# Expert groups of 2, 2, 4, 4 and 4 batches, and 65 unread products in TensorE's early waits

**Trace summary.** One profiled execution on the slowest core, in us unless ns is written; L12 is line 12 of the kernel. 1 busy time (PEld: TensorE's weight loads), 2 busy tenths in 40 slices (PEclk: granted clock), 3 DMA queues, 4 the chain that ended last, 5 costly groups with the idle time before them and its releaser, 6 DMA issues.

```text
span 383.3 us, 6456 instructions
## 1 busy us (share of the span) xinstructions
PE 346.9 (91%) x1808; PEld 288.2 (75%) x1808; DVE 266.0 (69%) x744; ACT 273.3 (71%) x578; POOL 242.9 (63%) x263
## 2 busy tenths in 40 slices
PE   1866786988999999999998999999999999999994
PEld 1634575876889888878887888878887787787883
DVE  7989899676566989479864798669874284448213
ACT  1443575442569788888787898777978894998992
POOL 3675754433346867677755857766678752798882
PEclk9988696556579999999999999999999998999998
DMA  6747475470204220140042300034100410000000
GB/s 202 183 118 172 129 183 131 116 172 14 52 2 102 58 58 3 41 110 0 8 83 86 74 2 1 8 103 118 52 1 2 133 38 0 1 29 0 2 0 27
DMA packets 32788, 25.05 MB, mean 65 GB/s; under 512 B 23057, under 2 KB 27377, under 8 KB 32754
## 3 DMA queue, kind: packets, MB, share of 16 engines
q1 hardware_dynamic: 32754, 24.64, 25.1%
HBM read 18.22 MB, written 6.41 MB: 64 GB/s over the span
## 4 chain that ended last, share of the span: by engine, by line
PE 76%; DVE 11%; issue 4%; ACT 4%; DMA 3%; SPq 1%; POOL 0%; DVEq 0%; ACTq 0%
PE bank_z L1275 8%; PE bank_y L1290 8%; PE bank_z L1276 7%; PE bank_z L1277 7%; PE bank_y L1291 7%; PE bank_y L1292 7%; PE bank_o L1231 6%; PE bank_m L1214 5%; PE bank_m L1303 3%; PE bank_s L1205 2%; PE bank_m L1158 2%; PE bank_o L1235 2%; PE bank_m L1159 2%; PE bank_m L1185 2%; PE bank_m L1149 1%
## 5 line engine op out<-in xcount | busy, mean ns | idle before, releaser
L601 POOL TENSOR_TENSOR hid_lo<-hid,hid_hi 128x512 fp32r<-128x512 f32 x128 | 165.5, 1300 | 67.8 <-ACT hid L798 65.9
L794 ACT ACTIVATE hid_hi<-bank_z,pk 128x512 fp32r<-128x512 f32 x128 | 88.6, 692 | 20.8 <-PE bank_z L1277 13.6
L798 ACT ACTIVATE hid<-bank_z,pk 128x512 f32<-128x512 f32 x128 | 88.5, 691 | 0.0
L1122 DVE SCALAR_TENSOR_TENSOR resid<-bank_m,gates,resid 128x128 f32<-128x128 f32 x128 | 36.0, 343 | 33.8 <-PE bank_m L1303 33.5
L1275 PE MATMUL bank_z<-x_hi,w_lo 128*128 128x512 f32 x128 | 56.7, 443 | 0.1
L1290 PE MATMUL bank_y<-hid_hi,w_lo 128*128 128x512 f32 x128 | 55.5, 434 | 0.4 <-ACT yT L811 0.4
L1277 PE MATMUL bank_z<-x_hi,w_hi 128*128 128x512 f32 x128 | 51.7, 404 | 0.0
L1276 PE MATMUL bank_z<-x_lo,w_hi 128*128 128x512 f32 x128 | 51.6, 403 | 0.0
L1291 PE MATMUL bank_y<-hid_hi,w_hi 128*128 128x512 f32 x128 | 51.2, 400 | 0.0
L1292 PE MATMUL bank_y<-hid_lo,w_hi 128*128 128x512 f32 x128 | 51.0, 399 | 0.0
L1231 PEld LDWEIGHTS bank_o<-vbd,probT 128*128 128x128 f32 x256 | 38.5, 213 | 2.4 <-ACT probT L776 1.0
(11 more groups left out here) (123 smaller groups left out, 662.5 us busy)
## 6 DMA issues: line engine op xcount, KB each, us to landing
k_stack<-k_spill SPq DMA_DIRECT2D x16, 308.0 KB, 3.9
w_raw<-w SPq DMA_DIRECT2D x16, 256.0 KB, 2.9
q_stack<-q_spill SPq DMA_DIRECT2D x8, 384.0 KB, 3.9
k_stack<-k_spill SPq DMA_DIRECT2D x16, 154.0 KB, 3.9
q_spill<-q_parts SPq DMA_DIRECT2D x8, 256.0 KB, 2.1
k_spill<-k_parts SPq DMA_DIRECT2D x64, 19.2 KB, 1.6
resid<-x SPq DMA_DIRECT2D x8, 128.0 KB, 4.3
q_spill<-q_parts SPq DMA_DIRECT2D x8, 128.0 KB, 2.0
```

What stands on the lines that cost most here:

```text
L601: nc.gpsimd.tensor_tensor(hid_lo[:, i % HIDS, 0:n], hid[:, i % HS, 0:n], hid_hi[:, i % HIDS, 0:n].bitcast(F32), ALU.subtract).then_inc(hid ...
L794: nc.scalar.activation(hid_hi[:, i % HIDS, 0:n], z, ACT.Relu, bias=bias)
L798: nc.scalar.activation(hid[:, i % HS, 0:n], z, ACT.Relu, bias=bias).then_inc(hid_ready, 1)
L1122: ins = v.scalar_tensor_tensor(r, src[:, b * C:(b + 1) * C], gates[:, g % 2, b, e:e + 1], r, ALU.mult, ALU.add)
```

**Old kernel.**

| what | before |
|---|---|
| median of two runs | 382.23 us |
| the profiled execution's own time | 385.25 us |
| its span | 383.3 us |
| mean granted clock of TensorE | 0.912 |
| PE busy | 346.9 us (91%) |
| PE weight loads | 288.2 us (75%) |
| VectorE busy | 266.0 us (69%) |
| ScalarE busy | 273.3 us (71%) |
| GpSimd busy | 242.9 us (63%) |
| share of PE in the chain that ended last | 76% |

**Reference program.**

```python
x = x + attn(layernorm(x))        # key, value, receptance; scan over 128 tokens; out
x = x + xattn(layernorm(x), ctx)  # per head: softmax(q k^T * scale) v, then Wo
xt = layernorm(x).reshape(B * S, D)
gates = entmax_bisect(xt @ Wr + br)                       # over 8 experts
h = relu(einsum('td,edf->etf', xt, W1) + b1[:, None, :])  # F = 512
y = einsum('etf,efd->etd', h, W2) + b2[:, None, :]
x = x + einsum('td,te->td', y, gates)
```

**Change tried.** The four groups of four batches become five groups of 2, 2, 4, 4 and 4. A new kind of step, `warm`, multiplies the identity with the first 256 columns of the constants into `bank_y`; nothing reads the result, and the first `down` step writes the bank anew. Its 65 instances stand at places 0 to 135 of TensorE's list, 60 of them ahead of the first `hidden` step (place 122; 105 before) and all ahead of the first `down` step (place 136; 116 before). The places of all steps on all engines are new.

```diff
-SIZES = (4, 4, 4, 4)
+SIZES = (2, 2, 4, 4, 4)
...
+WARM = 65
...
+    if kind == "warm":
+        return [(kind, j) for j in range(WARM)]
...
     "tensor": {
-        "turn2": (54, 63, 79, 101, 147, 176, 210, 228, 289, 317, 368, 381, 448, 463, 525, 526),
-        "hidden": (105, 107, 109, 115, 118, 122, 125, 126, 132, 140, 148, 149, 154, 161, 163, 168, 169, 178, 183,
-        "down": (116, 117, 121, 124, 129, 135, 145, 146, 157, 158, 162, 166, 173, 177, 179, 181, 191, 199, 200, 202,
...
+        "warm": (0, 4, 5, 8, 11, 12, 13, 14, 15, 19, 20, 21, 22, 23, 28, 29, 30, 33, 34, 36, 37, 39, 40, 42, 43, 44,
+            46, 47, 48, 49, 50, 51, 52, 55, 56, 58, 60, 62, 63, 65, 66, 68, 69, 72, 75, 78, 79, 90, 92, 93, 97, 105,
+            107, 108, 111, 113, 115, 117, 118, 119, 124, 125, 126, 132, 135),
+        "turn2": (114, 116, 208, 210, 272, 300, 357, 367, 423, 472, 517, 532, 615, 643, 658, 665),
+        "hidden": (122, 123, 127, 130, 134, 137, 142, 146, 147, 148, 157, 164, 169, 170, 182, 185, 189, 193, 196,
+        "down": (136, 138, 141, 145, 150, 151, 154, 156, 165, 174, 181, 186, 190, 191, 194, 199, 202, 203, 206, 207,
...
+            def warm():
+
+                mm(bank_y[:, 0:2 * P], ident, pk[:, 0:2 * P], start=True, stop=True)
+
...
-                   "down": down, "gated": gated}
+                   "down": down, "gated": gated, "warm": lambda st: warm()}
```

More of the change, by code:

```diff
@@ L117 @@
     "sync": {
[L118 to L124, removed]
+        "replicate": (0, 1, 3, 12, 21, 22, 23, 38, 39, 45, 46, 58, 61, 67, 70, 71),
@@ L125 @@
+        "load": (2, 5, 6, 9, 13, 15, 17, 18, 19, 24, 25, 28, 31, 32, 33, 41),
+        "keys": (4, 7, 11, 29, 34, 35, 43, 49, 51, 55, 57, 63, 65, 72, 74, 80),
+        "stack": (8, 10, 20, 30, 36, 37, 44, 50, 52, 56, 59, 64, 66, 73, 75, 82),
+        "query": (14, 26, 40, 47, 53, 60, 68, 78),
+        "ask": (16, 27, 42, 48, 54, 62, 69, 79),
+        "store": (76, 77, 81, 83, 84),
     },
     "gpsimd": {
-        "stats0": (0, 1, 2, 3, 5, 7, 17, 20),
-        "exponent": (None, 4, None, None, None, 9, None, None, None, 18, None, None, None, 28, None, None, None, 37,
-            None, None, None, 63, None, None, None, 106, None, None, None, 132, None, None),
@@ L130 @@
[L130 to L134, removed]
[5 rows of a table removed]
-        "support": (47, 89, 126, 174),
+        "stats0": (0, 1, 2, 3, 6, 7, 16, 28),
+        "exponent": (None, 4, None, None, None, 9, None, None, None, 14, None, None, None, 21, None, None, None, 30,
+            None, None, None, 97, None, None, None, 119, None, None, None, 136, None, None),
@@ L141 @@
+        "denominator": (5, 15, 20, 29, 70, 109, 130, 148),
+        "split": (8, 10, 11, 13, 17, 18, 19, 23, 24, 26, 33, 42, 43, 50, 59, 73),
+        "stats1": (12, 22, 46, 63, 91, 126, 144, 157),
+        "stats2": (25, 27, 52, 55, 80, 88, 104, 105, 123, 137, 150, 156, 179, 187, 192, 195),
+        "hidden": (31, 32, 34, 35, 36, 37, 38, 39, 40, 41, 45, 47, 48, 49, 51, 53, 54, 56, 57, 58, 60, 61, 62, 64,
[7 rows of a table added]
+        "support": (44, 71, 115, 165, 207),
     },
     "scalar": {
-        "turn0": (0, 8, 17, 28, 95, 104, 272, 347),
@@ L144 @@
[L144 to L158, removed]
@@ L159 @@
-        "turn_heads": (60, 64, 86, 100, 135, 146, 183, 204, 252, 271, 314, 332, 389, 397, 455, 456),
-        "turn2": (65, 75, 89, 106, 144, 168, 197, 215, 264, 288, 330, 340, 396, 411, 457, 458),
-        "hidden": (112, 113, 114, 120, 121, 122, 129, 132, 141, 142, 145, 152, 153, 157, 158, 167, 170, 176, 179,
[6 rows of a table removed]
-        "down": (125, 126, 127, 128, 147, 148, 149, 150, 159, 160, 161, 162, 172, 173, 174, 175, 189, 190, 191, 192,
[6 rows of a table removed]
+        "turn0": (0, 8, 12, 30, 35, 39, 82, 340),
+        "key": (1, 13, 22, 33, 68, 234, 304, 346),
@@ new lines @@
+        "value": (2, 16, 17, 37, 81, 266, 312, 364),
+        "exp": (3, 4, 5, 6, 18, 19, 24, 27, 29, 31, 40, 41, 58, 62, 70, 73, 74, 115, 124, 153, 255, 260, 263, 267,
+            313, 325, 329, 339, 353, 356, 357, 359),
+        "receptance": (7, 21, 23, 34, 69, 271, 309, 358),
+        "split": (9, 15, 20, 26, 32, 36, 38, 43, 61, 65, 78, 96, 98, 123, 143, 154),
+        "keys": (10, 11, 14, 56, 75, 120, 121, 210, 218, 278, 282, 332, 363, 403, 416, 457),
+        "turn1": (25, 63, 134, 187, 238, 338, 391, 422),
@@ new lines @@
+        "query": (28, 66, 140, 198, 249, 341, 393, 445),
+        "scores": (42, 44, 45, 46, 51, 52, 55, 57, 83, 84, 95, 100, 103, 109, 111, 114, 165, 166, 170, 171, 179, 180,
+            185, 186, 223, 224, 231, 232, 237, 239, 250, 251, 283, 285, 293, 294, 305, 306, 316, 328, 361, 362, 375,
+            376, 384, 385, 390, 394, 414, 417, 430, 431, 440, 443, 451, 455, 471, 476, 479, 480, 492, 495, 501, 510),
+        "turn_probs": (47, 48, 49, 50, 53, 54, 59, 60, 88, 89, 101, 108, 112, 113, 116, 117, 168, 169, 176, 177, 182,
+            184, 195, 196, 229, 230, 235, 245, 246, 252, 254, 262, 286, 295, 296, 297, 315, 323, 324, 331, 370, 371,
+            378, 383, 388, 389, 392, 401, 419, 428, 439, 441, 446, 456, 460, 465, 481, 482, 490, 491, 498, 499, 518,
+            519),
@@ L175 @@
+        "turn_heads": (64, 67, 122, 125, 188, 209, 261, 268, 311, 345, 395, 409, 468, 496, 509, 522),
+        "turn2": (71, 72, 149, 150, 200, 220, 272, 280, 326, 373, 407, 418, 484, 508, 521, 523),
+        "hidden": (76, 77, 79, 80, 85, 86, 87, 90, 97, 99, 102, 110, 118, 119, 126, 131, 132, 133, 135, 141, 142,
[7 rows of a table added]
+        "down": (91, 92, 93, 94, 104, 105, 106, 107, 127, 128, 129, 130, 136, 137, 138, 139, 145, 146, 147, 148, 157,
[7 rows of a table added]
     },
     "tensor": {
-        "turn0": (0, 5, 10, 17, 84, 97, 300, 392),
@@ L178 @@
[L178 to L193, removed]
@@ L194 @@
-        "turn_heads": (46, 52, 73, 91, 130, 152, 195, 221, 275, 302, 349, 371, 435, 450, 519, 520),
-        "attended": (48, 53, 75, 92, 136, 155, 197, 223, 278, 305, 352, 375, 437, 453, 521, 522),
-        "turn2": (54, 63, 79, 101, 147, 176, 210, 228, 289, 317, 368, 381, 448, 463, 525, 526),
-        "hidden": (105, 107, 109, 115, 118, 122, 125, 126, 132, 140, 148, 149, 154, 161, 163, 168, 169, 178, 183,
[6 rows of a table removed]
-        "router": (108, 236, 387, 533),
-        "down": (116, 117, 121, 124, 129, 135, 145, 146, 157, 158, 162, 166, 173, 177, 179, 181, 191, 199, 200, 202,
[6 rows of a table removed]
@@ L212 @@
-        "gated": (141, 159, 180, 187, 206, 227, 251, 260, 281, 292, 314, 324, 350, 365, 379, 396, 415, 443, 457, 475,
-            476, 486, 508, 543, 550, 560, 570, 578, 588, 596, 599, 603),
+        "warm": (0, 4, 5, 8, 11, 12, 13, 14, 15, 19, 20, 21, 22, 23, 28, 29, 30, 33, 34, 36, 37, 39, 40, 42, 43, 44,
[3 rows of a table added]
+        "key": (2, 17, 31, 45, 110, 313, 393, 444),
+        "value": (3, 24, 25, 57, 131, 349, 408, 461),
+        "receptance": (6, 26, 32, 53, 112, 356, 401, 456),
+        "context": (9, 10, 18, 91, 120, 175, 176, 284, 295, 364, 371, 430, 462, 510, 527, 577),
@@ new lines @@
+        "mixed": (27, 71, 159, 205, 290, 418, 478, 521),
+        "turn1": (35, 98, 195, 257, 320, 433, 496, 539),
+        "query": (38, 104, 200, 268, 330, 439, 499, 564),
+        "scores": (61, 64, 67, 70, 74, 77, 83, 85, 128, 129, 139, 140, 149, 152, 158, 160, 223, 224, 229, 232, 234,
+            240, 245, 246, 298, 299, 304, 305, 311, 312, 318, 329, 361, 365, 370, 373, 391, 395, 398, 404, 457, 458,
+            466, 469, 473, 481, 486, 488, 520, 522, 530, 531, 542, 554, 560, 563, 592, 594, 597, 603, 604, 610, 621,
+            628),
@@ new lines @@
+        "turn_probs": (73, 76, 80, 81, 88, 89, 94, 96, 143, 144, 155, 161, 166, 168, 171, 173, 236, 237, 241, 242,
+            250, 251, 262, 264, 308, 309, 314, 324, 325, 334, 339, 344, 376, 380, 387, 389, 411, 419, 421, 429, 467,
+            468, 480, 484, 490, 493, 498, 506, 535, 544, 556, 557, 566, 574, 582, 584, 607, 611, 619, 620, 631, 633,
+            649, 651),
+        "probs_v": (82, 84, 86, 87, 95, 99, 100, 102, 153, 162, 163, 167, 172, 177, 178, 179, 239, 243, 244, 252,
+            259, 263, 275, 276, 321, 326, 333, 336, 341, 345, 346, 347, 382, 390, 396, 397, 428, 432, 434, 436, 483,
+            491, 492, 497, 503, 507, 508, 516, 547, 555, 562, 565, 585, 596, 599, 606, 616, 627, 630, 639, 654, 655,
+            656, 657),
@@ new lines @@
+        "turn_heads": (101, 106, 180, 184, 258, 282, 342, 351, 407, 446, 501, 524, 591, 626, 642, 659),
+        "attended": (103, 109, 183, 188, 261, 289, 348, 355, 410, 451, 504, 526, 602, 637, 647, 661),
+        "turn2": (114, 116, 208, 210, 272, 300, 357, 367, 423, 472, 517, 532, 615, 643, 658, 665),
+        "router": (121, 213, 374, 540, 671),
+        "hidden": (122, 123, 127, 130, 134, 137, 142, 146, 147, 148, 157, 164, 169, 170, 182, 185, 189, 193, 196,
[7 rows of a table added]
+        "down": (136, 138, 141, 145, 150, 151, 154, 156, 165, 174, 181, 186, 190, 191, 194, 199, 202, 203, 206, 207,
```

(59 more changed lines are left out.)

**Predicted.** TensorE was taken to bound the kernel from 110 us on. From 382.2 us, less 26 to be won, plus 3 for unread products, 5 for small groups and 7 for VectorE and attention, came 371 us, range 360 to 381.

**Outcome.** Faster: a run takes 4.0% less time than it did.

| | before | after |
|---|---|---|
| median | 386.28 us (10 runs) | 369.47 us (11 runs) |
| lowest to highest | 381.58 to 388.54 | 367.26 to 371.59 |
| ratio, 95% interval | | 0.9604 (0.9557 to 0.965) |
| profiled span | 383.3 us | 367.7 us |
| mean granted clock | 0.912 | 0.995 |

The changed kernel is 4.0% faster. Each ratio in this document compares executions in the faster of two states alone, and is not the quotient of the two medians beside it, which differs from it by up to 0.8 of a per cent (0.957 here).

The account below looks back on a forecast made before the run.

Parts of the forecast that it names:

- Where the time can be won: Before 110 us: only what TensorE gets done there can shorten the time, at most about 26 us; afterwards TensorE bounds.
- The clock: Before 110 us: some 14 us lost from 60 to 98, another 6 to 110; unread products should keep it near full.
- The price of the unread products: Mostly in waits from 20 to 60 us: 65 take 14 us at full clock, 28 at half; 3 us on the path.
- The small groups: Two groups of 2: 384 expert products of 256 columns replace 192 of 512; 0.13 us allowed each, 5 us in all.
- The early start: First expert product at 98.3 us, second batch turned at 78: expert work can fill TensorE some 20 us earlier.
- What is held back: Set against the 26 us: 3 for unread products, 5 for weight loads, 7 for VectorE and attention's data chain.
- The way to slower: Clock still 0.50 from 60 to 110 us, unread products cost 28, small groups 5: about 392 us; slower by over 2%: 0.11.

**Why the prediction was right, and where its terms were off.**

The main cause of the 4.0% is TensorE's granted clock before 110 us: over these 110 us it was 0.72 before and 1.00 after. It comes in two parts of about equal size, each known to about one per cent. The unread products hold the clock up, and taking them out shows it: without them, all else as changed, the kernel took 378.06 us instead of 369.47, with 0.50 from 50 to 70 us. The groups of two with the new orders give the other 2.0% (ratio 0.980, 0.970 to 0.990, without any unread product): the first expert product starts at 77.0 us instead of 98.3, and the clock is back at 0.97 in the window from 80 to 90 us instead of after 110 us. That this second part acts by the clock too is read from the accounts below and was not tested by itself. The first 110 us, before and after:

```profile
core 0: us, PE busy (x) PEld busy (x) DVE busy (x) ACT busy (x) POOL busy (x), PEclk, DMA share, GB/s
0.00:110.00 110.00, 81.66 (x344) 66.64 (x345) 87.98 (x255) 50.41 (x131) 54.09 (x87) 0.72 0.50 128
0.00:110.00 110.00, 98.48 (x626) 87.69 (x627) 98.73 (x293) 68.62 (x185) 73.69 (x114) 1.00 0.48 124
```

TensorE's time can be split for each profiled run. From the changed kernel (348.0 us busy, clock 0.995) less 28.2 us of unread products, the real work takes some 319.8 us at full clock, and 319.0 with groups of four. What a run is busy beyond that and its unread products is put down to the lower clock. These are estimates from each run's busy time and span, good to 2 or 3 us. A check on them: the clock can cost no more than its missing share of the span, which is 0.010 x 368.6 = 3.7 us with unread products of half width, where the table has 6.0, and 9.0 us where it has 10.5; in the changed kernel it is 1.8 us, where the table has none.

| kernel | span | unread | lost to the clock | idle | sum of the three |
|---|---|---|---|---|---|
| before | 383.3 | 0 | 27.9 | 36.4 | 64.3 |
| before, 43 unread in its waits | 375.0 | 18.6 | 10.5 | 26.9 | 56.0 |
| before, 65 unread spread | 399.4 | 28.2 | 17.7 | 34.5 | 80.4 |
| changed, none unread | 377.9 | 0 | 21.0 | 37.1 | 58.1 |
| changed, first 37 unread | 373.6 | 16.0 | 13.7 | 24.1 | 53.8 |
| changed, last 28 unread | 368.8 | 12.1 | 7.2 | 29.7 | 49.0 |
| changed, unread at half width | 368.6 | 14.3 | 6.0 | 28.5 | 48.8 |
| changed | 367.7 | 28.2 | 0 | 19.7 | 47.9 |

Point by point:

- **Where the time can be won.** The forecast said that TensorE bounds the kernel from 110 us on, so that only the time before counts. This held as far as idle time goes: from 110 to 340 us its idle time is 3.0 us of 230 before and 3.1 after.
- **The clock.** It was forecast to stay near full, and did (1.00 in every window up to 110 us). The most that could be won was put at 26 us, 20 of them clock loss between 60 and 110 us. The table has more: 27.9 us of clock loss for the whole run, since the clock was below full from 20 to 50 us as well (0.70 to 0.83), and 36.4 us of idle time, much of it before 60 us.
- **The price of the unread products was mis-sized by two.** The forecast took 14 us at full clock, 0.44 us for two. Those two are the two instructions of one fp32 product, and all 65 take 28.2 us. It mattered little for the end: with products of half the width, 14 us less work, the kernel took 368.66 us. At the same granted clock that kernel was some 2 us faster (an estimate: 368.48 to 370.44 us against 370.78 to 371.59 at 0.990 to 0.991), so the 3 us that the forecast allowed on the path were of the right order.
- **The small groups.** The forecast allowed 0.13 us for an expert product of 256 columns and 5 us in all. They start every 0.118 us against 0.232 us for 512 columns, so 384 x 0.118 - 192 x 0.232 = 0.8 us. More was added elsewhere: ScalarE's copy of a hidden tile takes 0.480 us for 256 columns and 0.690 us for 512, so its two copies rose from 177.1 to 193.6 us. From 98 to 110 us ScalarE was busy for 11.55 of 12 us and TensorE idle for 1.0, in waits that mostly ended with GpSimd's difference of two such copies (0.6 us) and a VectorE step (0.4 us). Whether ScalarE's extra work costs the end anything was not tested.
- **The early start.** It was put at some 20 us, from a second batch turned (its normalized tokens transposed) at 78 us. That row was the third batch; the second was turned at 65.85 us. The start moved by 32.6 us (65.7 against 98.3), mostly since the experts no longer wait for the fourth batch (95.93 us). Of this the two-batch groups with their orders account for 21.3 and the unread products for 11.3. It is not a gain by itself: mixing and attention of later batches are left for later. The 21.3 us went with a 5.4 us shorter span, which the table has as 6.9 us less clock loss, 0.7 us more idle time and 0.8 us more work. So the early expert work did not lessen idle time, as the forecast had it; by these accounts it brought the clock back sooner.
- **What is held back.** The forecast kept back 15 us of 26 and reached a gain of 2.9%; measured were 4.0%. That its 371 us lies so near to 369.47 is in part luck. In the table's terms the change won 27.9 us of clock loss and 16.7 us of idle time and spent 28.2 us on unread products and 0.8 us on small groups, 15.6 us in all. The forecast had less to win (26 us), less to pay, and 382.2 us to start from, where ten executions of the kernel before have a median of 386.28. At full clock the data chain ran faster too: the second batch was turned at 63.3 us, and at 74.9 us in the changed kernel without its unread products.
- **The way to slower** was that unread products cost 28 us and the clock stays low. In the changed kernel it did not happen. Much of it did in the kernel before with 65 of them spread by place: it took 401.02 us against 382.92, at 0.50 from 80 to 90 us.

What stays open: the 2.0% of the groups and orders was not divided between the size of the groups and the orders, and no kernel with groups of four in a new order was tried. So it isn't shown that small groups are needed at all.

**What to carry to other kernels.**

Where TensorE waits on another engine and a stretch of dense but small products follows, look at the granted clock of the stretch behind the wait. Here the kernels with 20 us of such work at 0.50 had spans 5.9 us (only the last 28 unread products left out) and 10.2 us (all left out) longer than the one at 1.00. Products that nobody reads can hold the clock, but where they stand and how many they are decides: in the kernel before, 43 of them in the waits gave 1.8%, and 65 spread by place cost 4.2%. In the changed kernel the last 28 of 65, ahead of and within the dense stretch, gave a ratio of 0.966 where all gave 0.960. Before pricing a product from a row, see whether it is one instruction or two.

**What the runs showed of the hardware.**

- A TensorE that is busy by the profile is not at full clock for that. Before, it was busy for 12.00 of 12 us from 98 to 110 us at 0.50; without the unread products 19.40 of 20 us from 50 to 70 us at 0.50, in products of 18 to 308 columns and transposes. In the other direction the clock was 1.00 from 20 to 30 us with 8.83 of 10 us busy when the unread products had half the width. The page "TensorE: Matmul & The Clock Gate" of the Trainium skill, in its Part 1 on the clock gate, says that the default state is throttled and that activity releases it; the rise at 80 us instead of 110 us once expert products come earlier agrees, the 12.00 us at 0.50 show that being busy is not enough.
- The clock accounts for much of the spread between runs of one kernel: the kernel before took 382.15 us at a mean clock of 0.926, 384.90 at 0.917 and 387.16 at 0.899, and the changed kernel, at 0.990 to 0.999, spread over 4.3 us instead of 7. It does not account for all: at 0.917 the kernel before took 382.44 to 384.90 us.
- A load of 128 x 128 weights ahead of each 256-column product stayed hidden: 0.118 us from start to start, half of the 0.232 us for 512 columns to within 0.002 us.
